# First sequence's Q and K parts moved SBUF to SBUF into the score operands, and V weighed in runs of 32 products instead of 16

## The chip, the cores and the metric

The kernel is one program on the eight cores of one Trainium2 chip. Each core computes the whole decoder for one sequence of the batch of eight, and the first layer's attention for all eight sequences, since the capacity rule of the first mixture of experts counts tokens over the whole batch. No data passes between cores. The metric is device time in microseconds of the slowest core; lower is better.

## What is computed

Input x is 8 sequences x 256 tokens x 128 features. Six layers are added to x in turn. The part that matters here is the second, an attention of 16 heads of width 8 with a bias from a distance matrix:

```python
x = x + _L0_attn_ref(_layernorm(x), ...)          # log-space recurrence ("rnn")
# _L0_xattn_ref(query=_layernorm(x), key_=ctx, value=ctx, distances, ...)
q = (query @ Wq.T + bq) * d ** (-0.5)
k = key_ @ Wk.T + bk
v = value @ Wv.T + bv
scores = jnp.einsum('bhqd,bhkd->bhqk', q, k)
scores = scores + (-jnp.log(distances + 1e-09) * jnp.abs(distance_scaling))[:, None]
attn = jax.nn.softmax(scores, axis=-1)
out = jnp.einsum('bhqk,bhkd->bhqd', attn, v)
x = x + out.reshape(b, sq, e) @ Wo.T + bo
x = x + _L0_ffn_ref(_layernorm(x), ...)           # 8 experts, top 2, with a capacity
x = x + _L1_attn_ref(_layernorm(x), ...)          # gated linear attention
x = x + _L1_xattn_ref(_layernorm(x), ctx, ...)    # mLSTM, 4 heads
x = x + _L1_ffn_ref(_layernorm(x), ...)           # 8 experts, top 2
```

## The kernel before

**Slots and units.** The eight sequences are eight slots, the core's own first (slot 0). A slot has 16 units; a unit is one half of the 256 queries (128) against all 256 keys, for two heads. Per unit TensorE makes two score products (`scores`, L1037), DVE adds the distance bias and finds the negative row maximum (L1572), ACT takes the exponential into `prob` (L787), TensorE transposes `prob` in four pieces into PSUM (`turn_probs`, L1056), ACT (or DVE, for the first two units of a slot) copies them to `pT` (L774, L1555), and TensorE multiplies them with V (`weigh`, L1078), V standing as 32 columns at a `tile_position`, so that four products use four column groups of the array. `weigh` handles two units (four heads) in one run: 8 products in the program, 16 matmul instructions on the chip, since a float32 product is two. Buffers form rings: `pT` has PT_RING = 5 units, `prob` and the biased scores four, PSUM two units for scores and two for transposes.

**Score operands.** Q and K are split into three bfloat16 parts each (`qk_p`: Q or K, part, 256 tokens, on 128 partitions that are feature d times head h), and all nine pairs of parts are stacked on 72 rows, so that one bfloat16 product gives a nearly exact one. `qr` holds, in each row block of eight features, the part of Q that belongs to that pair, `kr` the matching part of K: 72 rows x 16 heads x 256 tokens, two buffers for alternate slots. Features have to move from 128 partitions to 8 rows with 16 heads side by side, so the parts go through DRAM: `k_to_dram` and L534 or L497 write `qk_p` into `bounce_k` and `bounce_q`, and `spread` (L483) reads them back, 24 rows a transfer. For slot 0, K's parts go as soon as all three are cut (`k_cut`), Q's one by one (`q_cut`); Q is read back in two halves of the heads, and unit 0 waits for the first half. For later slots `bounce_qk` does both.

**What sets the order.** Each engine's program is written out by hand as a set of lanes (generators): opening, rnn(k), proj(k), attention, outcome(k) and so on. Each step yields a due time in slots, and `together` merges the lanes by due time. `OPENING_US` is the assumed start of attention: a step of the opening at u us has due time (u - OPENING_US) / SLOT_US. The steps of sequence 1's recurrence have a table in microseconds (`SECOND_RNN`), the other steps have constants with leads (`RNN_AHEAD`, `PROJ_AHEAD`; a more negative lead means a later step). Inside an engine the merged order is fixed; semaphores do the rest. TensorE's filler products on zeros (`keep_clock`, L911) stand in the opening and after attention.

**Queue.** All DMAs are issued by SyncE, in the order of its block: x and weights, distances, K's bounce of slot 0, x of sequence 2, Q's bounce, then the bounce of slot 1 and the weights of the experts in between. SyncE waits where a transfer's source isn't ready, and everything behind it waits too.

**Later layers.** `u36` and `umax_t` hold rows of the mLSTM gates; POOL clears them in the opening (`set_buffers`).

## Time and profile before

| | us |
|---|---|
| median of 3 runs (lowest, highest) | 342.02 (339.66, 342.51) |
| the profiled execution | 341.28 |
| its span on the slowest core (core 3) | 339.6 |
| spans of the eight cores | 334.3 to 339.6 |
| busy: TensorE / ACT / DVE / POOL | 310.0 / 244.5 / 234.8 / 69.6 |
| DMA traffic | 29.83 MB |

The span runs from the first to the last instruction of a core; the profiled execution's time is 1.7 us longer than it. Rows in the profile name an engine, a line of the kernel, an operation and its tiles (out<-in), a count, and times. PE is TensorE's multiplying, PEld its loading of weights, SPq the queue of SyncE in which DMAs are issued. "Idle before" is the idle time of an engine just ahead of an instruction, and the arrow names what ended it. The chain of waits is followed back from the last instruction to what released each step. PEclk is the clock granted to TensorE, as a share of 2.4 GHz; 0.5 is 1.2 GHz.

### The profile page before, as it was taken

The numbers are of one execution on the slowest core, as the hardware profiler recorded it, in microseconds if no ns is written. First come the engines' busy times: TensorE is split into PE (matmuls) and PEld (weight loads), VectorE is DVE, ScalarE is ACT, GpSimd is POOL, SyncE is SP. The second block draws the span as 40 slices with busy tenths as digits, with TensorE's granted clock in tenths as the row PEclk, the third lists the DMA queues.
The fourth block names the chain that finished last, engine by engine and source line by source line (L and its number), as shares of the span: only waits on it lengthen the run. The fifth ranks groups of instructions, "written<-read, shape, count | busy, mean of one in ns | idle before, by whom it ended". The sixth has DMA issues, their size and how long they took to land.

```text
span 339.6 us, 8399 instructions; the slowest of 8 cores (334.3 to 339.6 us)
## 1 busy us (share of the span) xinstructions
PE 310.0 (91%) x2821; PEld 249.4 (73%) x2821; DVE 234.8 (69%) x973; ACT 244.5 (72%) x560; POOL 69.6 (20%) x95
## 2 busy tenths in 40 slices
PE   1886898999999999999999999999988998979996
PEld 1776666777677887877887877788857786757996
DVE  2667468689989979989978987767646594543112
ACT  1784578999999899899999989988982231305441
POOL 4233050251250260233223113000000040120000
PEclk9999589999999999999999999999999999998999
DMA  7845116948338328606205304944040000000000
GB/s 175 256 116 134 52 53 154 288 116 202 97 84 182 95 66 152 143 3 152 54 1 140 66 1 111 215 129 126 2 125 2 0 0 2 0 0 2 2 2 15
DMA packets 26679, 29.83 MB, mean 88 GB/s; under 512 B 2876, under 2 KB 21700, under 8 KB 25428
## 3 DMA queue, kind: packets, MB, share of 16 engines
q1 hardware_dynamic: 26636, 29.29, 34.1%
q8 instruction: 23, 0.38, 0.4%
q14 instruction: 20, 0.16, 0.2%
HBM read 24.95 MB, written 4.33 MB: 86 GB/s over the span
## 4 chain that ended last, share of the span: by engine, by line
PE 60%; DVE 11%; ACT 8%; issue 8%; DMA 7%; SPq 2%; POOL 1%; DVEq 0%; POOLq 0%; ACTq 0%
PE bank L1056 12%; PE bank L1141 9%; PE bank L1078 7%; PE bank L924 5%; PE bank L1037 5%; PE bank L1327 5%; ACT prob L787 4%; PE bank L1160 3%; DMA kr<-bounce_k 2%; DMA bounce_k<-qk_p 2%; PE bank L933 2%; DMA rnn_pack<-in_rnn_pack 2%; ACT pT L774 2%; DVE mix L1572 2%; DVE mix L1413 1%
## 5 line engine op out<-in xcount | busy, mean ns | idle before, releaser
L787 ACT ACTIVATE prob<-mix,mneg 128x256 f32<-128x256 f32 x256 | 121.0, 514 | 8.9 <-DVE mneg L1572 8.7
L1572 DVE CUSTOM_DVE_ANT_0 mix<-bank,nb 128x256 f32<-128x256 f32 x256 | 97.1, 418 | 22.2 <-PE bank L1037 18.0
L1056 PE MATMUL bank<-rnn_pack,prob 128*128 128x128 f32 x512 | 81.7, 282 | 0.1
L1056 PEld LDWEIGHTS bank<-rnn_pack,prob 128*128 128x128 f32 x512 | 57.9, 143 | 15.1 <-issue 12.2
L774 ACT COPY pT<-bank 128x512 f32<-128x512 f32 x112 | 65.2, 582 | 4.8 <-PE bank L1056 4.4
L1037 PE MATMUL bank<-kr,qr 72*128 72x256 bf16 x256 | 50.0, 278 | 4.4 <-DMA qr<-bounce_q 3.0
L1078 PE MATMUL bank<-pT,v_pad 128*32 128x128 f32 x1024 | 41.3, 278 | 3.1 <-ACT pT L774 3.0
L1078 PEld LDWEIGHTS bank<-pT,v_pad 128*32 128x32 f32 x1024 | 24.4, 109 | 18.7 <-issue 10.7
L1037 PEld LDWEIGHTS bank<-kr,qr 72*128 72x128 bf16 x256 | 24.8, 101 | 12.0 <-DMA qr<-bounce_q 3.1
L924 PE MATMUL bank<-n_rnn_xnT,rnn_pack 128*128 128x256 f32 x96 | 30.4, 429 | 1.3 <-ACT n_rnn_xnT L703 1.3
L1141 PE MATMUL bank<-w_down,hid 128*128 128x128 f32 x256 | 31.2, 276 | 0.0
L1141 PEld LDWEIGHTS bank<-w_down,hid 128*128 128x128 f32 x256 | 30.2, 192 | 0.5
L911 PE MATMUL bank<-idle_zeros 128*128 128x256 f32 x120 | 28.6, 385 | 1.0 <-ACT y_exp L834 1.0
L911 PEld LDWEIGHTS bank<-idle_zeros 128*128 128x128 f32 x120 | 22.0, 190 | 4.2 <-ACT y_exp L834 1.1
L711 ACT ACTIVATE mix<-bank,b_rnn_half 128x256 f32<-128x256 f32 x48 | 21.0, 480 | 5.5 <-PE bank L924 5.0
L893 ACT ACTIVATE hid<-bank,later_pack 128x256 f32<-128x256 f32 x32 | 13.5, 472 | 13.2 <-PE bank L1327 13.0
L924 PEld LDWEIGHTS bank<-n_rnn_xnT,rnn_pack 128*128 128x128 f32 x96 | 18.0, 216 | 4.5 <-ACT n_rnn_xnT L703 2.4
L1572 DVE DVE_READ_ACCUMULATOR2_ANT mneg<- 128x1 f32 x256 | 21.2, 83 | 0.0
L1850 DVE SCALAR_TENSOR_TENSOR x_e<-bank,gate,x_e 128x128 f32<-128x128 f32 x16 | 4.9, 346 | 20.2 <-PE bank L1141 20.2
L631 POOL TENSOR_TENSOR mix<-mix,qk_p 128x512 f32<-128x512 f32 x7 | 8.2, 1164 | 50.0 <-DVE qk_p L1545 50.0
L703 ACT COPY n_rnn_xnT<-bank 128x256 f32<-128x256 f32 x10 | 3.8, 379 | 18.1 <-PE bank L916 18.1
L1327 PE MATMUL bank<-n_moe_xnT,w_up 128*128 128x256 f32 x64 | 16.7, 412 | 0.0
(269 smaller groups left out, 445.7 us busy)
## 6 DMA issues: line engine op xcount, KB each, us to landing
kr<-bounce_k SPq DMA_DIRECT2D x24, 192.0 KB
w_up<-in_w_up SPq DMA_DIRECT2D x8, 512.0 KB, 8.2
w_down<-in_w_down SPq DMA_DIRECT2D x8, 512.0 KB, 10.2
qr<-bounce_q SPq DMA_DIRECT2D x21, 192.0 KB
nb<-in_dist SPq DMA_DIRECT2D x8, 256.0 KB, 5.6
bounce_k<-qk_p SPq DMA_DIRECT2D x8, 192.0 KB, 2.9
bounce_q<-qk_p SPq DMA_DIRECT2D x7, 192.0 KB, 2.8
later_pack<-in_later_pack SPq DMA_DIRECT2D x1, 1028.5 KB
```

What stands on the lines that cost most here:

```text
L711: ins = nc.scalar.activation(dst[:, e], gate_bank(k, g)[:, e * S:(e + 1) * S], ACT.Tanh, bias=b_rnn_half[:, g * EH + e:g * EH + e + 1], sc ...
L774: nc.scalar.copy(pT[:, unit % PT_RING], bank[TURN + unit % 2][:]).then_inc(pT_act.sem, 1)
L787: last = nc.scalar.activation(prob[:, unit % PROB_RING, j], sc[:, unit % SC_RING, j], ACT.Exp, scale=-1.0, bias=mneg[:, k % 2, col:col + 1])
L893: last = nc.scalar.activation(hid[:, e % HID_RING, 2 * c2 + c], bank[2 * (e % 2) + c2][:, c * S:(c + 1) * S], ACT.Gelu, bias=b_up[:, f:f + 1])
L911: nc.tensor.matmul(bank[idle][:, 0:S], idle_zeros[:, 0:P], idle_zeros[:], start=True, stop=True)
L924: ins = nc.tensor.matmul(gate_bank(k, g)[:, half(e)], w_rnn[:, c * P:(c + 1) * P], n_rnn.xnT[:], start=True, stop=True)
L1037: last = nc.tensor.matmul(bank[SCORE + unit % 2][:, half(j)], qr[:, k % 2, h, tok(qt)], kr[:, k % 2, h, :], start=True, stop=True)
L1056: last = nc.tensor.transpose(bank[TURN + unit % 2][:, tok(NT * j + kt)], prob[:, unit % PROB_RING, j, tok(kt)], ident[:])
L1078: last = nc.tensor.matmul(bank[VALUE][g * GROUP:(g + 1) * GROUP, to:to + P], window, pT[:, unit % PT_RING, tok(NT * j + kt)], start=first, ...
L1141: last = nc.tensor.matmul(to[:, tok(n)], hid[:, e % HID_RING, c, tok(n)], w_down[:, e, c], start=(c == 0), stop=(c == FC - 1))
L1327: last = nc.tensor.matmul(bank[2 * (e % 2) + c2][:, half(c)], w_up[:, e, f:f + P], n_moe.xnT[:], start=True, stop=True)
L1572: last = nc.vector.tensor_tensor_reduce(sc[:, unit % SC_RING, j], bank[SCORE + unit % 2][:, j * S:(j + 1) * S], nb[:, k, qt], 1.0, BIG, AL ...
```

## The change

For slot 0, K and Q no longer go through DRAM. `place_rows` sends one part of Q or K straight from `qk_p` into the three row blocks of `qr` or `kr` that hold it, 8 rows a transfer; nine transfers for K and nine for Q, each three issued when their part is cut, all counted by one semaphore `first_qr`. Unit 0 waits for all 18. Slots 1 to 7 keep their bounce.

`weigh` handles four units (eight heads) in one run, 32 matmul instructions; it stands where every second run stood. `PT_RING` goes from 5 to 6, and `u36` and `umax_t` no longer have room of their own but lie in `attn` and `attnT`, so POOL clears them after the first layer's attention instead of in the opening. The assumed start of attention and the leads of sequences 1 and 2 are altered.

```diff
-QUADS = UNITS // 2
+OCTETS = UNITS // 4
-SC_RING, PROB_RING, PT_RING, V_RING = 4, 4, 5, 3
+SC_RING, PROB_RING, PT_RING, V_RING = 4, 4, 6, 3
-RNN_AHEAD = (None, None, -0.01)
-PROJ_AHEAD = (None, -0.10, -0.08)
-OPENING_US, SLOT_US = 33.5, 27.0
+RNN_AHEAD = (None, None, -0.11)
+PROJ_AHEAD = (None, -0.25, -0.08)
+OPENING_US, SLOT_US = 29.5, 27.0
...
-              0.99: 17.95, 0.97: 18.9}
+              0.99: 18.5, 0.97: 18.9}
...
+        umax_t = attnT
         umax = umax_t[0:MH, :]
-        u36 = sb("u36", [36, S])
+        u36 = attn[0:36].rearrange("p n h d -> p (n h d)")
...
+            def place_rows(dst, which, part):
+
+                for t in range(PARTS):
+                    n = t * PARTS + (part if which == 0 else (part - t) % PARTS)
+                    sp.dma_start(dst[n * HD:(n + 1) * HD, 0], qk_p[:, which, part]).then_inc(first_qr, 16)
...
-            sp.wait_ge(k_cut, PARTS)
-            k_to_dram(k_out)
+            for part in range(PARTS):
+                sp.wait_ge(k_cut, part + 1)
+                place_rows(kr, 1, part)
             load_ctx(2)
-            sp.wait_ge(k_out, 32)
-            spread(kr, bounce_k, 1, 0, first_qr[0])
             load_x(2)
             for part in range(PARTS):
                 sp.wait_ge(q_cut, part + 1)
-                sp.dma_start(bounce_q[part], qk_p[:, 0, part]).then_inc(q_out, 16)
-            sp.wait_ge(q_out, 16 * PARTS)
-            for i in range(2):
-                spread(qr, bounce_q, 0, 0, first_qr[i], i * H // 2, (i + 1) * H // 2)
+                place_rows(qr, 0, part)
...
+                pool.wait_ge(attn_y.sem, 1)
+                nc.gpsimd.memset(u36[:], 0.0).then_inc(rows_cleared, 1)
+                nc.gpsimd.memset(umax_t[:], 0.0).then_inc(rows_cleared, 1)
...
                     if unit >= PT_RING:
-                        act.wait_ge(pv_done.sem, (unit - PT_RING) // 2 + 1)
+                        act.wait_ge(pv_done.sem, (unit - PT_RING) // 4 + 1)
...
                     if unit == 0:
-                        pe.wait_ge(first_qr[0], 32 * PARTS)
-                    elif unit == H // 4:
-                        pe.wait_ge(first_qr[1], 16 * PARTS)
+                        pe.wait_ge(first_qr, 16 * 2 * PAIRS)
...
-                    wait_copied(2 * quad)
-                    wait_copied(2 * quad + 1)
+                    for n in range(4):
+                        wait_copied(4 * octet + n)
                     for kt in range(NT):
-                        for h in range(4 * t, 4 * t + 4):
+                        for h in range(8 * t, 8 * t + 8):
...
-                    if WEIGH_LAG < unit and (unit - WEIGH_LAG) % 2 == 1:
-                        weigh((unit - WEIGH_LAG) // 2)
+                    if WEIGH_LAG < unit and (unit - WEIGH_LAG) % 4 == 3:
+                        weigh((unit - WEIGH_LAG) // 4)
...
                 if k == 1:
-                    dve.wait_ge(k_out, 32)
-                    dve.wait_ge(q_out, 16 * PARTS)
+                    dve.wait_ge(first_qr, 16 * 2 * PAIRS)
```

On TensorE, at the end of the opening, this stood after the last filler products (`idle_zeros`): keys and values of sequence 1 (`ctxT_f`), then the scores of units 0 and 1 (`kr,qr`), the transposes of the two norms (`n_rnn_xn` of sequence 2, `n_att_xn` of sequence 1), and so on.

```order
L911 MATMUL bank<-idle_zeros 128x256 x3
L938 MATMUL bank<-ctxT_f,row_pack 128x256
L942 MATMUL bank<-row_pack,ctxT_f 128x128 x2
L1037 MATMUL bank<-kr,qr 128x256 x4
L916 MATMUL bank<-rnn_pack,n_rnn_xn 128x128 x2
L916 MATMUL bank<-rnn_pack,n_att_xn 128x128 x2
L1037 MATMUL bank<-kr,qr 128x256 x2
```

Of the change, at the same place:

```order
L910 MATMUL bank<-idle_zeros 128x256 x3
L1034 MATMUL bank<-kr,qr 128x256 x4
L937 MATMUL bank<-ctxT_f,row_pack 128x256
L941 MATMUL bank<-row_pack,ctxT_f 128x128 x2
L1034 MATMUL bank<-kr,qr 128x256 x2
L915 MATMUL bank<-rnn_pack,n_rnn_xn 128x128 x2
L1034 MATMUL bank<-kr,qr 128x256 x4
L915 MATMUL bank<-rnn_pack,n_att_xn 128x128 x2
```

The scores of units 0 and 1 moved ahead of the keys and values of sequence 1, and those of units 2 to 4 ahead of the transposes of `n_att_xn`.

On DVE, in slot 0, the two cuts of sequence 1's parts (`CAST qk_p<-mix 128x2x256`) stood between the bias steps of the units (each unit is two pairs of ISA rows); before, from the bias of unit 4 on, with the first cut just ahead of it:

```order
L1536 SCALAR_TENSOR_TENSOR logit_x<-bank,n_att_std,bowr 128x8 x2
L1545 CAST qk_p<-mix 128x2x256
L1555 COPY pT<-bank 128x512
L1572 ISA mix,mneg<-bank,nb 128x256
L1572 ISA mneg 128x1
L1572 ISA mix,mneg<-bank,nb 128x256
L1572 ISA mneg 128x1
L1555 COPY pT<-bank 128x512
```

Of the change, from the bias of unit 4 (after the copy of unit 0) to the first cut:

```order
L1551 COPY pT<-bank 128x512
L1568 ISA mix,mneg<-bank,nb 128x256
L1568 ISA mneg 128x1
L1568 ISA mix,mneg<-bank,nb 128x256
L1568 ISA mneg 128x1
L1551 COPY pT<-bank 128x512
L1568 ISA mix,mneg<-bank,nb 128x256
L1568 ISA mneg 128x1
L1568 ISA mix,mneg<-bank,nb 128x256
L1568 ISA mneg 128x1
L1533 SCALAR_TENSOR_TENSOR logit_x<-bank,n_att_std,bowr 128x8 x2
L1541 CAST qk_p<-mix 128x2x256
```

The first cut now follows the bias of unit 5 instead of unit 3; the second, not shown, that of unit 7 instead of unit 5.

On TensorE in slot 3, the runs of `weigh` (`pT,v_pad`; the order counts products of the program, two matmul instructions each) stood one to two units before:

```order
L1078 MATMUL bank<-pT,v_pad 32x128 x8
L1056 MATMUL bank<-rnn_pack,prob 128x128 x4
L1037 MATMUL bank<-kr,qr 128x256 x2
L924 MATMUL bank<-n_rnn_xnT,rnn_pack 128x256
L1056 MATMUL bank<-rnn_pack,prob 128x128 x4
L924 MATMUL bank<-n_rnn_xnT,rnn_pack 128x256
L1037 MATMUL bank<-kr,qr 128x256 x2
L1078 MATMUL bank<-pT,v_pad 32x128 x8
```

Of the change, from a run to the next:

```order
L1075 MATMUL bank<-pT,v_pad 32x128 x16
L1053 MATMUL bank<-rnn_pack,prob 128x128 x4
L1034 MATMUL bank<-kr,qr 128x256 x2
L923 MATMUL bank<-n_rnn_xnT,rnn_pack 128x256
L1053 MATMUL bank<-rnn_pack,prob 128x128 x4
L923 MATMUL bank<-n_rnn_xnT,rnn_pack 128x256
L1034 MATMUL bank<-kr,qr 128x256 x2
L1053 MATMUL bank<-rnn_pack,prob 128x128 x4
L1034 MATMUL bank<-kr,qr 128x256 x2
L1053 MATMUL bank<-rnn_pack,prob 128x128 x4
L923 MATMUL bank<-n_rnn_xnT,rnn_pack 128x256 x2
L1034 MATMUL bank<-kr,qr 128x256 x2
```

The second run of each pair moved up into the one behind it: four units of transposes and scores now stand between two runs.

## Rows read from the trace of the kernel before

**Rows 1.** Spans and mean granted TensorE clock of the cores.

```profile
core 0: 338.2 us, clock 0.980
...
core 3: 339.6 us, clock 0.980
```

**Rows 2.** Stretches: length, busy us of each engine, PEclk, DMA share, GB/s.

```profile
34.40:61.50 27.10, 24.10 (x196) 17.79 (x196) 19.02 (x89) 20.15 (x49) 7.13 (x8) 0.81 0.39 98
...
143.50:170.90 27.40, 27.08 (x293) 21.35 (x292) 25.62 (x116) 25.44 (x61) 7.32 (x9) 1.00 0.27 65
...
225.00:257.00 32.00, 30.43 (x351) 24.53 (x350) 17.55 (x75) 25.91 (x58) 0.22 (x1) 1.00 0.23 68
```

**Rows 3.** Chain of waits, core 3, 20 to 72 us: start, us, what.

```profile
26.14 4.27 DMA bounce_q<-qk_p
...
54.37 7.13 DMA kr<-bounce_k
```

**Rows 4.** Timeline of TensorE: start, us, what, idle before and what ended it.

```profile
29.11 1.46 PE L911 MATMUL bank<-idle_zeros 128*128 128x256 f32 x6
...
34.41 0.61 PE L1037 MATMUL bank<-kr,qr 72*128 72x256 bf16 x4 [2.96 <-DMA qr<-bounce_q]
...
61.54 0.39 PE L1037 MATMUL bank<-kr,qr 72*128 72x256 bf16 x2 [0.57 <-DMA kr<-bounce_k]
```

**Rows 5.** Timeline of POOL, DVE and SyncE's queue, 21 to 27 us.

```profile
21.61 0.64 POOL L605 TENSOR_TENSOR x_att<-x_in,att_pack 128x256 f32<-128x256 f32 x1 [0.71 <-DVE bo_rep L1467]
...
23.49 0.29 DVE L1472 CAST qk_p<-mix 128x256 bf16<-128x256 f32 x1 [1.99 <-ACT mix L741]
...
24.61 0.43 DVE L1477 TENSOR_TENSOR qk_p<-mix,qk_p 128x256 bf16<-128x256 f32 x1
...
25.20 1.37 SPq L534 DMA_DIRECT2D bounce_q<-qk_p  x3
```

**Rows 6.** Chain of waits, core 4, 28 to 60 us.

```profile
28.65 2.67 DMA qr<-bounce_q
```

**Rows 7.** Score products of cores 3, 4, 0: duration ns, first and last start.

```profile
L1037 PE MATMUL bank<-kr,qr x256: 269/274/421, 34.4 to 247.9; 72*128 72x256 bf16 x128
...
L1037 PE MATMUL bank<-kr,qr x256: 269/273/421, 31.4 to 244.4; 72*128 72x256 bf16 x128
...
L1037 PE MATMUL bank<-kr,qr x256: 268/273/422, 32.3 to 244.9; 72*128 72x256 bf16 x128
```

**Rows 8.** Timeline of DVE in slot 0: the cuts of sequence 1.

```profile
41.98 0.42 DVE L1545 CAST qk_p<-mix 128x512 bf16<-128x512 f32 x1
...
46.78 0.42 DVE L1548 CAST qk_p<-mix 128x512 bf16<-128x512 f32 x1
```

**Rows 9.** Chain of waits, core 3: transposes, a run, the transposes behind it.

```profile
61.93 0.44 PE bank L1056 x4
...
63.03 0.57 PE bank L1078 x16
63.60 0.59 PE bank L1056 x4
```

**Rows 10.** Waits, 61.5 to 250 us: us in total, times, longest.

```profile
PEld bank L1078 <- ACT pT L774: 4.6, 14, 0.7
ACT pT L774 <- PE bank L1056: 3.6, 8, 0.6
```

**Rows 11.** Timeline of POOL at the start of the later layers, and a memset.

```profile
3.41 0.30 POOL L579 MEMSET u<- 36x256 f32 x1
...
272.57 1.27 POOL L672 TENSOR_TENSOR mix<-mix 128x512 f32<-128x512 f32 x1 [6.48 <-ACT mix L857]
```

**Rows 12.** Stretches as in rows 2, for the DMA rate at their end.

```profile
17.00:19.60 2.60, 2.60 (x18) 2.39 (x17) 2.22 (x9) 2.57 (x4) 0.24 (x1) 1.00 0.37 117
62.60:65.40 2.80, 2.80 (x36) 2.30 (x34) 1.78 (x10) 2.80 (x8) 0.00 (x0) 1.00 1.04 355
157.50:163.00 5.50, 5.27 (x62) 4.04 (x61) 5.43 (x20) 5.19 (x14) 0.00 (x0) 1.00 0.77 171
```

More of the change, by code:

```diff
@@ L284, in decoder @@
         k_cut = ctx.enter_context(nc.semaphore("k_cut"))
-        k_out = ctx.enter_context(nc.semaphore("k_out"))
         q_cut = ctx.enter_context(nc.semaphore("q_cut"))
-        q_out = ctx.enter_context(nc.semaphore("q_out"))
-        first_qr = [ctx.enter_context(nc.semaphore(f"first_qr{i}")) for i in range(2)]
+        first_qr = ctx.enter_context(nc.semaphore("first_qr"))
         att_setup = ctx.enter_context(nc.semaphore("att_setup"))
@@ L491, in bounce_qk @@
                 sp.wait_ge(parts_ready.sem, k)
-                if k == 1:
-                    sp.wait_ge(first_qr[0], 32 * PARTS)
-                    sp.wait_ge(first_qr[1], 16 * PARTS)
-                else:
+                if k >= 2:
                     sp.wait_ge(qr_in.sem, qr_in.at(k - 2, qr_in.per))
@@ L578, in set_buffers @@
                 nc.gpsimd.memset(ctx_tok[:, :, :, MD:MD + 1], 1.0).then_inc(buffers_set, 1)
-                nc.gpsimd.memset(u36[:], 0.0).then_inc(buffers_set, 1)
-                nc.gpsimd.memset(umax_t[:], 0.0).then_inc(buffers_set, 1)
                 nc.gpsimd.memset(chosen[:], 0.0).then_inc(buffers_set, 1)
@@ L1057, in turn_probs, with weigh @@
                     last.then_inc(p_turned.sem, 1)
-                def weigh(quad):
-                    k, q = divmod(quad, QUADS)
-                    qt, t = divmod(q, H // 4)
+                def weigh(octet):
+                    k, q = divmod(octet, OCTETS)
+                    qt, t = divmod(q, H // 8)
                     if q == 0:
@@ L1282, in middle @@
                 yield 0.535
-                pe.wait_ge(buffers_set, BUFFERS)
+                pe.wait_ge(rows_cleared, 2)
                 for h in range(MH):
@@ L1553, in turned_copy @@
                     if unit >= PT_RING:
-                        dve.wait_ge(pv_done.sem, (unit - PT_RING) // 2 + 1)
+                        dve.wait_ge(pv_done.sem, (unit - PT_RING) // 4 + 1)
                     nc.vector.tensor_copy(pT[:, unit % PT_RING], bank[TURN + unit % 2][:]).then_inc(pT_dve.sem, 1)
```

13 lines of the change are left out of this document (7 added, 6 removed).

## Prediction, made before the changed kernel was run

> **What bounds the kernel now.** I read the spans of the eight cores first [rows 1], then the busy time by stage, the chain of waits, the stretch around the first scores, and the waits of the attention stage. The profiled execution took 341.28 us for a span of 339.6 on its slowest core, core 3. The median of the three runs is 342.02, 0.7 above it. I make the sum against 341.28 and add nothing for that difference.
>
> Attention has eight slots of 16 units. From slot 1's first scores at 61.54 to the last scores at 247.9 it is 186 us for seven slots, some 27 us each [rows 4, 7]. TensorE is what fills them: busy 27.08 us in a stretch of 27.4 that holds most of slot 3, against 25.44 for ACT and 25.62 for DVE [rows 2]. The next engine is thus less than 2 us a slot behind, and a saving on TensorE of more than that would not arrive.
>
> Ahead of that lies an opening bounded by transfers. The chain of waits holds Q's write to DRAM (4.27 us) and, for slot 1, the reading of K (7.13 us) [rows 3]. TensorE ends its filler products at 29.11 + 1.46 = 30.57, does the keys and values of sequence 1, then sits idle 2.96 us until the first scores at 34.41, released by the transfer of qr [rows 4].
>
> **The first scores.** Removed: two bounce writes and three reads for K, three writes and six reads for Q, with the two waits between writing and reading. Added: 18 transfers of 64 KB, nine for K and nine for Q. The first part of Q is cut at 23.49 + 0.29 = 23.8, the last at 24.61 + 0.43 = 25.0 [rows 5]. SyncE's queue issues three such transfers from qk_p in 1.37 us, 0.46 each [rows 5]. Nine from 23.8 on end at 23.8 + 9 x 0.46 = 27.9, so the last is issued at 27.5; the queue, not the cuts, is what is late. The load of x for sequence 2 now stands ahead of them and waits for x_att, which ends at 21.61 + 0.64 = 22.25 [rows 5]: no delay. K's nine take 4.1 us of queue from about 16.7 on and are through before that. How long a transfer from SBUF to SBUF takes to land no row shows. The nearest is core 4's last read into qr that counted: 2.67 us from issue to landing [rows 6]. With it the operands are there at 27.5 + 2.67 = 30.2, just inside the filler products. I take the scores at 30.6, 3.8 us earlier than 34.4. That is the lower bound, since TensorE itself isn't free sooner; the upper one is the first rival.
>
> What of it lasts? In the trace, cores differ in just this start: core 4 began its scores at 31.4 and core 0 at 32.3, and their last scores start at 244.4 and 244.9 where core 3's start at 247.9 [rows 7]. So 3.0 and 2.1 us earlier at the start were 3.5 and 3.0 at the end: a head start passes through all slots. Against that the order changes. Scores 0 and 1 now stand ahead of the keys and values of sequence 1, and the cuts of that sequence's Q and K on DVE come two units later. From the second cut (46.78 in core 3) to slot 1's first scores (61.54, as kr lands at 54.37 + 7.13 = 61.5) it is 14.8 us of POOL, writes and reads [rows 3, 4, 8], none of which the change touches. If the cut moves with the start it is at 43.0 and slot 1 starts at 57.8, 3.8 earlier. If the two units cost their full 2 x 27/16 = 3.4 us, slot 1 starts at 61.2, 0.3 earlier. TensorE's granted clock was 0.81 over slot 0 [rows 2], so part of it ran at the lower of its two levels, 1.2 GHz, after the idle stretch; with less idling ahead the units should run no slower. I take 3.3 us, between what cores 4 and 0 kept.
>
> **The products with V.** Today 64 runs (eight a slot) of 16 matmul instructions; afterwards 32 of 32. The number of products and their work stay. What changes is entering and leaving a run. Four transposes take 0.44 us where they follow other products, 0.11 each; a run of 16 takes 0.57 and the four transposes behind it 0.59 [rows 9]. Four products of 32 columns run abreast (16 in a row would be 1.76 us), so a run is four rounds of 0.11 = 0.44, and the overhead is 0.13 in it plus 0.15 behind it, 0.28 us. Each pair of runs joined saves 0.28: 32 pairs, 9.0 us at most, nothing at least. Slot 0 is bounded by data, so its four pairs give nothing; the 28 of slots 1 to 7 give 7.8, 1.1 us a slot, less than the 1.6 to 1.8 by which ACT and DVE trail TensorE in slot 3 [rows 2]. But part of ACT's and DVE's idle time is dependence and not room, so I take 0.8 of it: 6.3 us. In the last slots (225 to 257 us) TensorE is busy 30.43 of 32 and ACT 25.91 [rows 2], so there it should arrive whole.
>
> The longer run needs its four units copied; it comes as long after the last of them as before (unit n + 4), and with six buffers in place of five a copy waits for a run issued two units before, not three. I cost this at nothing: TensorE waited for copies 4.6 us in 14 waits over the attention stage, 0.7 at the longest [rows 10], and that lag is unchanged.
>
> **The rest.** Two memsets move from POOL's opening to the start of the later layers, where POOL sits idle 6.48 us ahead of its first multiplication [rows 11]; a memset of that size took 0.3 us, so 0.6 if that cover were gone. DVE's first cut for sequence 1 now waits for the landing of K and Q, about 30 us, and stands at 42 [rows 8]: free.
>
> **The slowest core.** The measure is the slowest of eight. From the last scores to the end core 3 takes 339.6 - 247.9 = 91.7 us, core 0 338.2 - 244.9 = 93.3 [rows 1, 7]. If the starts come together, the core with the longest tail decides. That is between 0 and 1.6 us; I take 0.8.
>
> Sum: 341.28 - 3.3 - 6.3 + 0.8 = 332.5 us.
>
> **The rivals.**
> Narrow transfers. Each new transfer writes 8 rows of SBUF, where the bounce reads write 24. Those reads run at 171 GB/s with nothing else issued, while loads into 128 rows reach 355 [rows 12]. If it is the rows that limit, one row takes 171/24 = 7.1 GB/s, eight take 57, and 65.5 KB need 1.15 us against 0.46 of issue. K's nine would start as the distance loads drain (117 GB/s left in 17 to 19.6 us [rows 12]), at about 18.5, and end at 28.9; Q's, behind them in the same queues, at 39.2. Half way, 0.7 us a transfer, Q's nine end at 18.5 + 18 x 0.7 = 31.1, a loss of 0.5 against my start; that is inside the likeliest case. Chance of the full price 0.19.
>
> The wait for slot 1. The two-unit delay is paid in full and slot 1 starts at 61.2: 341.3 - 0.3 - 6.3 + 0.8 = 335.5. Slot 1 did wait for its kr in core 3, 0.57 us [rows 4], which speaks for it; that cores 4 and 0 kept their head start speaks against. Chance 0.14.
>
> ACT and DVE set the pace of a slot already. Then shorter TensorE work buys nothing: 341.3 - 3.3 + 0.8 = 338.8. For it: three engines above 90% busy [rows 2]. Chance 0.08.
>
> The slower one: the run as an obstacle. The transposes and scores behind a run now wait four rounds, 0.44 us, longer. If ACT has less than that in hand when a run begins, it goes idle once per run, 28 x 0.44 = 12.3 us, and nothing is saved: 341.3 - 3.3 + 0.8 + 12.3 = 351. It decides from the point where ACT's stock falls below 0.44 us. Against it: two units of scores are issued ahead, and ACT waited for transposes 3.6 us in 8 waits only [rows 10]. Chance 0.07.
>
> **How the numbers follow.** The likeliest case keeps 0.52; it runs from 328 to 336. The range 328 to 341 takes in the slot-1 wait, the idle saving and half of the narrow transfers; outside are the slower rival (0.07), the upper half of the narrow transfers (0.08) and 0.04 below. About 1%, 3.4 us, is what a measurement of this kernel can tell from no change. Faster by more than that: 0.50 + 0.14 + 0.03 of the pace case + 0.04 of the narrow transfers = 0.71. Within 1%: 0.13 + 0.04 + 0.02 = 0.19. Slower: 0.07, and 0.03 for narrow transfers whose units also run slowly, 0.10.
>
> **What would show it.** First scores near 30.6 with no idle time ahead; above 36 the narrow transfers are true. Slot 1's first scores near 58. Runs of V of about 1.0 us, 32 of them, and slots of about 26.5 us; slots of 27.4 would mean ACT or DVE set the pace, longer ones with more waits of ACT for the transposes the obstacle. I am wrong if the transfers into 8 rows land late, or if the slots don't shorten.

## The result, and the profile after

The changed kernel takes 346.56 us (median of 4 runs, 343.32 to 347.93) against 342.26 for the kernel before; the ratio is 1.010, with a 95% interval of 1.005 to 1.015. The forecast was 332.5, faster. Executions in which one die was over 1% longer than the other at a lower clock, or that took over 1.5% longer than the fastest of the same kernel, are left out of this and of all later ratios. The profiled execution took 346.42 us, 5.1 more than the one of before.

The spans of the cores, to be read against [rows 1]: core 3 is again the slowest, and the cores now lie 10 us apart, where before it was 5.

```profile
core 0: 342.1 us, clock 0.975
...
core 3: 344.7 us, clock 0.970
...
core 6: 334.7 us, clock 0.984
```

Stretches by slot in core 3 (length, then busy us and instructions of TensorE, its weight loads, DVE, ACT and POOL, then the granted clock, the DMA share and GB/s). The first two lines are stretches of the opening, the others whole slots from first scores to first scores: 0, 1, 4, 6 and 7, counted from 0.

```profile
22.00:24.00 2.00, 1.54 (x9) 1.25 (x10) 0.11 (x2) 1.53 (x4) 1.79 (x3) 1.00 0.62 75
...
30.00:34.00 4.00, 1.17 (x6) 0.69 (x4) 1.70 (x10) 0.00 (x0) 0.73 (x1) 0.98 0.57 109
...
35.20:65.10 29.90, 23.03 (x187) 17.78 (x188) 21.07 (x97) 22.43 (x53) 8.54 (x10) 0.84 0.40 98
65.10:93.40 28.30, 26.41 (x276) 21.89 (x276) 20.53 (x94) 22.89 (x55) 7.92 (x9) 0.89 0.63 164
...
147.90:174.80 26.90, 26.41 (x294) 21.86 (x292) 25.11 (x117) 25.32 (x61) 7.31 (x9) 1.00 0.29 74
...
201.40:226.10 24.70, 22.85 (x271) 18.48 (x269) 17.82 (x83) 22.68 (x53) 4.05 (x4) 1.00 0.54 123
226.10:252.80 26.70, 25.71 (x298) 22.34 (x295) 18.08 (x75) 22.74 (x53) 0.22 (x1) 1.00 0.29 84
```

The same slots in the kernel before; its slot 0 stands in [rows 2]. (The stretch there that the prediction called slot 3 is slot 4 when counted from 0.)

```profile
61.50:87.30 25.80, 24.95 (x277) 19.49 (x278) 21.44 (x98) 24.11 (x59) 7.92 (x9) 1.00 0.72 199
...
142.70:170.30 27.60, 27.28 (x295) 21.54 (x294) 25.81 (x118) 25.58 (x60) 7.32 (x9) 1.00 0.27 67
...
197.60:222.10 24.50, 23.36 (x270) 18.32 (x268) 17.51 (x81) 23.00 (x53) 4.05 (x4) 1.00 0.55 132
222.10:247.90 25.80, 25.80 (x282) 21.58 (x279) 17.59 (x75) 22.21 (x51) 0.22 (x1) 1.00 0.23 69
```

Slot by slot this gives the whole loss of core 3: first scores 0.8 later (35.2 for 34.4), slot 0 2.8 longer (29.9 for 27.1), slot 1 2.5 longer (28.3 for 25.8), slots 2 to 7 together 1.2 shorter (93.4 to 252.8 for 87.3 to 247.9), the rest 0.2 longer (91.9 for 91.7). That is 5.1. So all of it is lost before slot 2 starts, and the fewer, longer runs of products with V give back little. Slot 1's granted clock fell from 1.00 to 0.89 and explains part of its growth; slot 0's does not explain its own, since it was 0.81 before [rows 2] and is 0.84 now.

TensorE's timeline around the first scores and around slot 1, answering to [rows 4]: the fillers end at 31.17, the idle time ahead of the first scores is 4.04 us where it was 2.96, and slot 1 waits 3.23 us for its K where it waited 0.57.

```profile
29.71 1.46 PE L910 MATMUL bank<-idle_zeros 128*128 128x256 f32 x6
35.21 1.04 PE L1034 MATMUL bank<-kr,qr 72*128 72x256 bf16 x4 [4.04 <-DMA qr<-qk_p]
...
65.07 0.61 PE L1034 MATMUL bank<-kr,qr 72*128 72x256 bf16 x2 [3.23 <-DMA kr<-bounce_k]
```

SyncE's queue: K's nine transfers and Q's nine. They take 6.0 us each, 0.66 a transfer.

```profile
17.66 6.01 SPq L488 DMA_DIRECT2D kr<-qk_p  x9
...
24.82 6.00 SPq L488 DMA_DIRECT2D qr<-qk_p  x9
```

The chain of waits of core 3 (start, us, what), first the two transfers that it holds around slot 0, answering to [rows 3], then two stretches of slot 7. In the chain of before, slot 7 was TensorE's work alone up to its last 0.6 us.

```profile
30.21 4.96 DMA qr<-qk_p
...
55.84 9.18 DMA kr<-bounce_k
...
233.70 0.45 PE bank L1053 x4
...
234.24 0.05 ACT prob L786
...
234.63 0.58 ACT pT L773
...
235.35 1.08 PE bank L1075 x32
...
243.36 0.22 PE bank L1034 x2
243.58 1.01 PE bank L1075 x32
244.59 0.59 PE bank L1053 x4
```

A run of 32 that doesn't wait takes 1.01 us and the four transposes behind it 0.59, where a run of 16 took 0.57 and the transposes 0.59 [rows 9].

DVE's timeline, the two cuts of sequence 1, answering to [rows 8]: 11.8 and 13.5 us behind the first scores, where it was 7.6 and 12.4.

```profile
46.96 0.42 DVE L1541 CAST qk_p<-mix 128x512 bf16<-128x512 f32 x1
...
48.67 0.42 DVE L1544 CAST qk_p<-mix 128x512 bf16<-128x512 f32 x1
```

Score products of cores 3, 4 and 0, answering to [rows 7]: first and last start.

```profile
L1034 PE MATMUL bank<-kr,qr x256: 269/274/421, 35.2 to 252.8; 72*128 72x256 bf16 x128
L1034 PE MATMUL bank<-kr,qr x256: 269/274/421, 31.9 to 247.1; 72*128 72x256 bf16 x128
L1034 PE MATMUL bank<-kr,qr x256: 269/274/421, 35.0 to 248.6; 72*128 72x256 bf16 x128
```

And POOL's timeline: the two moved memsets are hidden, as the multiplication behind them waits for ACT (5.99 us of idle time for 6.48 in [rows 11]).

```profile
271.17 0.30 POOL L663 MEMSET attn<- 36x256 f32 x1
271.43 0.30 POOL L664 MEMSET attnT<- 128x256 f32 x1
277.72 1.27 POOL L671 TENSOR_TENSOR mix<-mix 128x512 f32<-128x512 f32 x1 [5.99 <-ACT mix L856]
```

### The profile page after: what moved, and what is told of

Read it like the earlier page. It is cut to its first block, busy times and chain, and to the rows that moved or that the text cites. A ratio compares the mean times of both kernels' runs of the same rounds, so it can differ in the third digit from the quotient of the medians.

```text
span 344.7 us, 8400 instructions; the slowest of 8 cores (334.7 to 344.7 us)
## 1 busy us (share of the span) xinstructions
PE 306.5 (89%) x2821; PEld 254.0 (74%) x2821; DVE 232.1 (67%) x973; ACT 244.1 (71%) x560; POOL 69.6 (20%) x95
## 4 chain that ended last, share of the span: by engine, by line
PE 65%; DVE 10%; issue 7%; DMA 6%; ACT 6%; SPq 2%; POOL 2%; DVEq 0%; POOLq 0%; ACTq 0%
PE bank L1053 12%; PE bank L1075 8%; PE bank L1138 8%; PE bank L1034 6%; PE bank L923 5%; PE bank L1324 5%; PE bank L1157 4%; DMA kr<-bounce_k 3%; ACT prob L786 2%; PE bank L915 2%; PE bank L1108 2%; DVE mix L1568 2%; ACT pT L773 2%; DMA rnn_pack<-in_rnn_pack 2%; PE bank L932 2%
## 5 line engine op out<-in xcount | busy, mean ns | idle before, releaser
L1568 DVE CUSTOM_DVE_ANT_0 mix<-bank,nb 128x256 f32<-128x256 f32 x256 | 97.1, 417 | 26.5 <-PE bank L1034 18.9
L1053 PE MATMUL bank<-rnn_pack,prob 128*128 128x128 f32 x512 | 80.4, 280 | 3.4 <-ACT pT L773 3.2
L1053 PEld LDWEIGHTS bank<-rnn_pack,prob 128*128 128x128 f32 x512 | 59.6, 143 | 14.8 <-issue 6.7
L1034 PE MATMUL bank<-kr,qr 72*128 72x256 bf16 x256 | 51.2, 283 | 11.2 <-DMA qr<-qk_p 4.0
L1034 PEld LDWEIGHTS bank<-kr,qr 72*128 72x128 bf16 x256 | 24.1, 101 | 20.5 <-DVE mneg L1568 6.4
L1075 PE MATMUL bank<-pT,v_pad 128*32 128x128 f32 x1024 | 35.5, 280 | 3.4 <-ACT pT L773 3.1
L1075 PEld LDWEIGHTS bank<-pT,v_pad 128*32 128x32 f32 x1024 | 27.0, 111 | 12.0 <-ACT pT L773 6.6
L1138 PE MATMUL bank<-w_down,hid 128*128 128x128 f32 x256 | 31.1, 275 | 0.0
L1138 PEld LDWEIGHTS bank<-w_down,hid 128*128 128x128 f32 x256 | 30.2, 192 | 0.4
L910 PE MATMUL bank<-idle_zeros 128*128 128x256 f32 x120 | 28.6, 385 | 1.0 <-ACT y_exp L833 1.0
L892 ACT ACTIVATE hid<-bank,later_pack 128x256 f32<-128x256 f32 x32 | 13.4, 471 | 13.2 <-PE bank L1324 13.0
L1551 DVE COPY pT<-bank 128x512 f32<-128x512 f32 x16 | 11.0, 689 | 10.6 <-PE bank L1053 10.6
```

What stands on the lines that cost most here:

```text
L910: nc.tensor.matmul(bank[idle][:, 0:S], idle_zeros[:, 0:P], idle_zeros[:], start=True, stop=True)
L1034: last = nc.tensor.matmul(bank[SCORE + unit % 2][:, half(j)], qr[:, k % 2, h, tok(qt)], kr[:, k % 2, h, :], start=True, stop=True)
L1053: last = nc.tensor.transpose(bank[TURN + unit % 2][:, tok(NT * j + kt)], prob[:, unit % PROB_RING, j, tok(kt)], ident[:])
L1075: last = nc.tensor.matmul(bank[VALUE][g * GROUP:(g + 1) * GROUP, to:to + P], window, pT[:, unit % PT_RING, tok(NT * j + kt)], start=first, ...
L1138: last = nc.tensor.matmul(to[:, tok(n)], hid[:, e % HID_RING, c, tok(n)], w_down[:, e, c], start=(c == 0), stop=(c == FC - 1))
L1568: last = nc.vector.tensor_tensor_reduce(sc[:, unit % SC_RING, j], bank[SCORE + unit % 2][:, j * S:(j + 1) * S], nb[:, k, qt], 1.0, BIG, AL ...
```

## The experiments

The theory after the first look had three causes: the transfers into eight neighbouring rows are slow; the new tables of places put the cuts of sequence 1 later; the runs of 32 gain in the middle slots and give it back in the last. Each was taken apart from the others. The tables, which the diff shows, set where pieces of sequence 1's and 2's work stand among the units. "Old tables" means the three (`OPENING_US`, `RNN_AHEAD`, `PROJ_AHEAD`) taken back together; the one altered entry of `SECOND_RNN` stayed as the change has it, and what each of the three does alone was not tried. e9 and e10 ran on another chip than e1 to e8, so ratios are compared and not times: there the kernel before took 343.90 us (median), where it took 341.31 in the session of e1 to e4 and 342.12 in that of e5 to e8.

The table below is worked out from the traces of all eight cores: when the scores start, how long slot 0 takes, and on how many cores the granted clock fell to 0.5 between 48 and 70 us. For most cores that is a second fall, as an earlier one lies between 32 and 38 us; for two of e4's seven and the one of e6 it is the first. Each row but the ratio is one profiled execution. e3 and e7 are not in the table: their profiled executions were the longest of their runs.

| kernel | first scores, mean (range) | slot 0, mean | fall at 48 to 70 us, cores | ratio to before |
|---|---|---|---|---|
| before | 33.4 (31.4 to 35.2) | 26.6 | 0 | 1 |
| changed | 33.1 (31.9 to 35.2) | 28.8 | 7 | 1.010 |
| e1 runs of 32 alone | 33.1 (31.4 to 34.5) | 26.3 | 0 | 1.004 |
| e2 direct path and tables | 35.7 (30.5 to 39.0) | 27.8 | 4 | 1.017 |
| e4 changed, rows spaced | 31.3 (30.2 to 33.2) | 27.6 | 7 | 1.002 |
| e5 e4 with old tables | 31.2 (30.2 to 32.5) | 27.6 | 0 | 0.994 |
| e6 e5 with runs of 16 | 31.2 (30.2 to 32.7) | 27.7 | 1 | 0.994 |
| e8 e5, 16 in slots 6 and 7 | 32.1 (30.6 to 33.1) | 26.4 | 0 | 0.991 |
| e9 tables alone | 33.0 (32.2 to 34.2) | 28.7 | 6 | 1.007 |
| e10 e8 with fillers | 31.4 (29.9 to 32.3) | 25.2 | 0 | 0.985 |

### e1: the runs of 32 alone

```
-RNN_AHEAD = (None, None, -0.11)
-PROJ_AHEAD = (None, -0.25, -0.08)
-OPENING_US, SLOT_US = 29.5, 27.0
+RNN_AHEAD = (None, None, -0.01)
+PROJ_AHEAD = (None, -0.10, -0.08)
+OPENING_US, SLOT_US = 33.5, 27.0
...
-                place_rows(kr, 1, part)
+            k_to_dram(k_out)
+            spread(kr, bounce_k, 1, 0, first_qr[0])
```

> The runs of 32 products alone: the bounce through DRAM, its semaphores and the three tables of places are those of the kernel before. Theory (three causes): the runs of 32 save 0.5 to 0.8 us in each of slots 3 to 5 and give 0.2 and 0.9 back in slots 6 and 7 and 0.3 after the last scores; first scores at 31 to 35 us as before, slot 0 some 26.8 us; in all 0.5 to 1.5 us under the kernel before (ratio 0.996 to 0.999). Rival (the long run is the obstacle that makes the changed kernel slow): ratio 1.008 to 1.015, and slot 0 some 29 us here too.

(The diff is against the changed kernel, and leaves out Q's bounce and the semaphores.) Measured: 1.0036 (1.0001 to 1.0071), 342.09 us, so the small gain that the theory expected is missing. Slots 3 to 5 took 26.5, 27.0 and 26.5 us on every core, as expected, for 27.3, 27.5 and 27.3 before; slots 6 and 7 took 24.7 and 26.9 for 24.5 and 25.8. Slot 0 is no longer than before. The rival's 0.8 to 1.5% is not there: the long run alone can't explain the changed kernel's 1%. Its stretches in core 3 for slots 4 and 7:

```profile
142.00:169.00 27.00, 26.50 (x294) 21.92 (x293) 25.20 (x116) 25.46 (x61) 7.32 (x9) 1.00 0.33 74
...
220.20:247.10 26.90, 25.65 (x297) 22.33 (x295) 17.97 (x75) 22.72 (x53) 0.22 (x1) 1.00 0.21 59
```

In slot 4 TensorE is busy 0.8 us less than before and the slot is 0.6 shorter. In slot 7 it was busy 25.80 of 25.8 before; now it is busy 25.65 of 26.9, so 1.2 us of waiting are new.

### e2: the direct path and the tables, V in runs of 16

```
-                    if WEIGH_LAG < unit and (unit - WEIGH_LAG) % 4 == 3:
-                        weigh((unit - WEIGH_LAG) // 4)
+                    if WEIGH_LAG < unit and (unit - WEIGH_LAG) % 2 == 1:
+                        weigh((unit - WEIGH_LAG) // 2)
```

> The transfers from SBUF to SBUF alone, with the changed kernel's tables of places; V again in runs of 16, PT_RING 5. Theory (three causes): slot 0 some 29.5 us, slots 3 to 5 of 27.3 to 27.5, the last slot 25.8; in all 4.5 to 6 us over the kernel before (ratio 1.013 to 1.018), a little more than the changed kernel. Rival (the long run is the obstacle): no slower than the kernel before (ratio 0.995 to 1.002).

(The diff leaves out the body of `weigh` and `PT_RING`, which are those of the kernel before.) Measured: 1.0167 (1.0105 to 1.0230), 346.69 us, as the theory had it: the loss is there without the long runs. It does not lie where the theory put it: slot 0 took 27.8 us on average and not 29.5, and the first scores came at 35.7. They lie further apart than in the changed kernel's one profile, 30.5 to 39.0 on eight cores with the same program, so with the narrow transfers the start is also uncertain.

### e3: the changed kernel with the old tables

```
-RNN_AHEAD = (None, None, -0.11)
-PROJ_AHEAD = (None, -0.25, -0.08)
-OPENING_US, SLOT_US = 29.5, 27.0
+RNN_AHEAD = (None, None, -0.01)
+PROJ_AHEAD = (None, -0.10, -0.08)
+OPENING_US, SLOT_US = 33.5, 27.0
```

> The changed kernel with the three tables of the kernel before (opening 33.5 us, RNN_AHEAD -0.01, PROJ_AHEAD -0.10): the same transfers, the same runs of 32, only the places in the engines' programs. Theory (three causes): first scores as in the changed kernel (32 to 35 us), the first cut of sequence 1 again 7.5 to 8 us behind them in place of 9 to 13, slot 0 some 27 us in place of 29.5, total 341 to 343 (ratio 0.997 to 1.002). Rival (slot 0 is long because TensorE's clock falls after the idle time ahead of the first scores, whatever the order): slot 0 stays at 29 us or more and the ratio at 1.008 to 1.012.

Measured: 1.0069 (1.0021 to 1.0116). Slot 0 took 25.2 to 27.0 us on cores 4 to 7 and the first cut fell 7.6 to 7.8 us behind the first scores, both as the theory had it. But the total lies between the theory's range and the rival's, and its interval overlaps that of the changed kernel, so this run alone doesn't say how much of the loss the tables are. The cores show where the rest sits: over the executions compared, the mean span of the eight cores is 337.0 us, as in the kernel before (336.9), and the span of the slowest is 341.6 against 339.4. With the old tables the direct path into neighbouring rows neither gains nor loses on the average core; it spreads the cores (first scores from 31.3 to 39.2 in the profile), and the time is that of the slowest.

### e4: the same transfers into spaced rows

```
-                    sp.dma_start(dst[n * HD:(n + 1) * HD, 0], qk_p[:, which, part]).then_inc(first_qr, 16)
+                    sp.dma_start(dst[n:PAIRS * HD:PAIRS, 0], qk_p[:, which, part]).then_inc(first_qr, 16)
```

> The changed kernel with the 72 rows of the first slot's operands in another order: a pair of parts goes to rows n, n + 9, ..., n + 63 in place of 8n to 8n + 7. The same 18 transfers of 64 KB from the same queue in the same order; the sum over the rows is the same. Theory (eight neighbouring rows limit a transfer): the rate in 20 to 27 us rises from some 72 GB/s to 100 or more (as many as the queue issues: 64 KB each 0.66 us), the last part of Q lands within 2.5 us of its issue in place of 5, first scores at 31 to 32.5 us on every core, total 1.5 to 3 us under the changed kernel (ratio 1.001 to 1.006). Rival (SyncE's 0.66 us an issue, or packets of 512 bytes, is the limit): rate, landing and first scores as in the changed kernel (32 to 35 us), ratio 1.008 to 1.012.

Measured: 1.0015 (0.9980 to 1.0049), 341.60 us. One line takes nearly the whole loss away. Stretches of core 4 while K's transfers run, the first with the end of a load beside them, the second with them alone:

```profile
20.00:22.00 2.00, 2.00 (x12) 1.79 (x11) 1.36 (x7) 1.97 (x4) 0.67 (x1) 1.00 0.41 116
22.00:24.00 2.00, 1.10 (x6) 0.49 (x5) 0.88 (x5) 1.65 (x5) 0.99 (x3) 1.00 0.38 102
```

The changed kernel needed 0.62 of the DMA engines' time for 75 GB/s, this one 0.38 for 102: per byte the engines are held 0.45 as long (0.38/102 against 0.62/75). In the packet records a packet of 512 bytes took 60 to 71 ns at the median of each microsecond from 21 to 27 of the changed kernel's core 3, and 27 ns here. Now the queue's 0.66 us a transfer looks like the limit, which gives 65.5 KB / 0.66 us = 99 GB/s. In core 3 the last issue ends at 29.22 and the scores start 1.7 us later; all cores wait 1.0 to 1.3 us:

```profile
23.34 5.88 SPq L488 DMA_DIRECT2D qr<-qk_p  x9
```

```profile
30.89 0.61 PE L1034 MATMUL bank<-kr,qr 72*128 72x256 bf16 x4 [1.18 <-DMA qr<-qk_p]
```

### e5 and e6: spaced rows and the old tables, with runs of 32 and of 16

> The changed kernel with the rows of the first slot's operands spaced (n, n + 9, ...) and the three tables of places of the kernel before: two of the three suspected causes gone, the runs of 32 kept. Theory: first scores at 30 to 32 us with 1.0 to 1.3 us of idle time, slot 0 some 26 us and no second fall of the granted clock at 53 to 60 us, which the spaced rows alone showed on seven of eight cores; ratio 0.992 to 0.998. Rival (the order of places doesn't matter, since the start of slot 1 is bound elsewhere): the same as spaced rows alone, 0.999 to 1.004.

> As the run before, and V in runs of 16 again (PT_RING 5): the transfers from SBUF to SBUF alone, with their rows spaced and the tables of the kernel before. It tells what the direct path is worth without its two faults. Theory: slots 3 to 7 as before (27.3, 27.5, 27.3, 24.5, 25.8), a start 2 us earlier passed on to the end; ratio 0.992 to 0.996. If the runs of 32 bring nothing at all, this is equal to the run before within 0.2%; if they bring what slots 3 to 5 show (2 us) less what slots 6 and 7 give back (1.3 us) it is 0.2% slower than it.

Measured: e5 0.9944 (0.9913 to 0.9974), e6 0.9937 (0.9909 to 0.9965). The old tables are worth 0.7% on top of the spaced rows. In the one profiled execution slot 0 didn't shorten for it, against the expectation; what changed there is that no core's clock fell at 48 to 70 us. On cores 2 and 3, the two slowest, it fell later, at 86 to 92 us, and slot 2 took 29.5 and 30.2 us where other cores took 27.9 to 28.8. And the runs of 32 bring nothing that can be told: e5 and e6 are equal. The direct path itself, with neither fault, is worth 0.6%: its first scores come at 31.2 on average, 2.2 us ahead of before.

### e7: fillers ahead of the first scores of the changed kernel

```
                 yield open_at(27.5)
-                keep_clock(3, VALUE)
+                keep_clock(9, VALUE)
```

> The changed kernel with nine filler products in place of three at 27.5 us of the opening, on zeros into a bank not yet in use, so that TensorE is busy some 2.9 us longer ahead of the first scores. Theory that part of the loss is the granted clock (0.5 over 5 to 10 us from the first scores on): the idle time ahead of the first scores falls below 2 us, the clock stays at 1.0 there on several cores, slot 0 is 1 to 2 us shorter, ratio 1.003 to 1.007. Rival (slot 0 waits for the data of sequence 1, not for TensorE): the clock stays up, slot 0 doesn't shorten, ratio 1.009 to 1.013.

Inconclusive. Its six runs went from 342.73 to 350.28 us, and no ratio comes of them. The first scores lay at 32.5 to 37.6 in the profile, a spread of 5 us, in which an effect of 1 to 2 us on slot 0 can't be told.

### e8: runs of 32 in slots 0 to 5, of 16 in slots 6 and 7

```
+        def in_run(unit):
+            return 4 if unit // UNITS < OCTET_SLOTS else 2
...
-                    if WEIGH_LAG < unit and (unit - WEIGH_LAG) % 4 == 3:
-                        weigh((unit - WEIGH_LAG) // 4)
+                    done = unit - WEIGH_LAG + 1
+                    if done >= 2 and done % in_run(done - 1) == 0:
+                        weigh(done - in_run(done - 1))
```

> As the spaced rows with the tables of before, and V in runs of 32 in slots 0 to 5 alone, of 16 in slots 6 and 7. Theory (the long run pays where TensorE sets the pace and costs where it waits for ACT): slots 3 to 5 of 26.5, 27.0, 26.6, slot 6 of 24.5, the last of 25.6 to 25.8 in place of 26.7; 1 to 1.6 us under the run with 32 everywhere, ratio 0.987 to 0.994, faster than both kernels. Rival (the loss in slots 6 and 7 is only the gain handed back, since the end is set by something else): no faster than the run with 32 everywhere.

The rest is as in e5. Measured: 0.9907 (0.9874 to 0.9940), 338.22 us, against 0.9944 for e5; the intervals overlap. Slots 6 and 7 of core 3:

```profile
192.50:218.00 25.50, 23.91 (x288) 18.81 (x286) 18.57 (x85) 23.28 (x54) 4.04 (x4) 1.00 0.52 119
218.00:243.60 25.60, 25.60 (x282) 21.55 (x279) 17.43 (x73) 22.14 (x51) 0.22 (x1) 1.00 0.29 76
```

Slot 7 is full again, 25.60 of 25.6, as before; slot 6 took 25.5, longer than with either length of run, which wasn't expected and isn't explained. Together they save 0.3 us of the 1.1 that the runs of 32 cost there (24.7 + 26.7 in e5, 24.5 + 25.8 before). Slot 0 is shorter than in e5 (26.4 for 27.6), but it starts 0.9 later, so little is left of that. Where the rest of the lead over e5 comes from, if it is one, this run doesn't show; in its profile the clock fell at 85 us on one core, in e5's on two. On its cores 0 and 2 the clock didn't fall at all before 100 us, and their slot 0 took 24.6 and 23.6 us, where the six others took 25.4 to 28.5.

### e9: the tables alone

```
-RNN_AHEAD = (None, None, -0.01)
-PROJ_AHEAD = (None, -0.10, -0.08)
-OPENING_US, SLOT_US = 33.5, 27.0
+RNN_AHEAD = (None, None, -0.11)
+PROJ_AHEAD = (None, -0.25, -0.08)
+OPENING_US, SLOT_US = 29.5, 27.0
```

> The kernel before with nothing changed but the three tables of places (opening 29.5, RNN_AHEAD -0.11, PROJ_AHEAD -0.25), as the changed kernel has them. Theory (the places alone lengthen slot 0): the first cut of sequence 1 falls 10 us or more behind the first scores in place of 7.6, TensorE has a gap at 50 to 60 us after which the granted clock falls a second time, slot 0 is 28 to 29.5 us in place of 26.8; ratio 1.004 to 1.009. Rival (the places fit the bounce as well as the direct path): slot 0 of 26.5 to 27.2, ratio 0.998 to 1.003.

Measured: 1.0069 (1.0040 to 1.0098), on the kernel before with its bounce. Slot 0 is 2.1 us longer, and the granted clock fell a second time on six of eight cores. The two go together only in part: slot 0 took 27.0 and 27.2 us on the two cores without a second fall, 28.5 to 28.6 on the three where it came after slot 0 had ended, and 29.6 to 30.3 on the three where it came inside. Stretches of core 0, then TensorE's timeline where the gap ends:

```profile
52.00:54.00 2.00, 1.23 (x20) 0.82 (x20) 1.97 (x4) 1.36 (x4) 0.00 (x0) 1.00 0.44 111
54.00:56.00 2.00, 1.51 (x9) 1.50 (x10) 1.12 (x8) 1.54 (x4) 0.00 (x0) 0.71 0.75 172
56.00:58.00 2.00, 2.00 (x17) 1.51 (x20) 0.60 (x2) 1.12 (x3) 0.00 (x0) 0.50 0.94 203
```

```profile
54.49 0.39 PE L1037 MATMUL bank<-kr,qr 72*128 72x256 bf16 x2 [1.03 <-DVE mneg L1572]
```

The scores at 54.49 wait 1.03 us for DVE, and the clock falls within the next two microseconds. DVE is late with their bias because it worked on the recurrence of sequence 2 from 50.85 to 53.68. The changed kernel shows the same in core 1, with 1.63 us, and there a run of V that began on the slow clock took 1.35 us:

```profile
55.71 0.39 PE L1034 MATMUL bank<-kr,qr 72*128 72x256 bf16 x2 [1.63 <-DVE mneg L1568]
...
58.90 1.35 PE L1075 MATMUL bank<-pT,v_pad 128*32 128x128 f32 x32
```

The gap doesn't decide it alone. Core 0 of the kernel before waits as long in slot 0, and its clock stays at 1.00 from 42 us to the end of that slot:

```profile
50.55 1.13 PE L933 MATMUL bank<-wd_rnn,mix 128*128 128x128 f32 x8 [1.03 <-DVE mix L1513]
```

That the gap made the clock fall is thus argued from the order in time, and not shown.

### e10: e8 with fillers in slot 0's gaps

```
                 scores(0)
                 scores(1)
+                keep_clock(1, VALUE)
...
                 turn(0, bank[RNN], k)
+                if k == 1:
+                    keep_clock(1, VALUE)
...
                 turn(1, bank[PROJ], k)
+                if k == 1:
+                    keep_clock(1, VALUE)
...
-                keep_clock(3, VALUE)
+                keep_clock(4, VALUE)
```

> The spaced rows, the tables of before, V in runs of 32 in slots 0 to 5 and of 16 in 6 and 7, and now four single filler products on zeros in slot 0's first units, where TensorE waits for the norms, the projections and the first parts of Q (0.4 to 1.2 us each). Theory (part of slot 0 is lost to the granted clock, which fell to 0.5 for some 6 us from 36 us on in six of eight cores, though only 0.2 to 1.5 us of idle time lay ahead): the clock stays at 1.0 on more cores, those cores' slot 0 takes 24 to 25.5 us as the two undisturbed cores' did (24.6 and 23.6), ratio 0.983 to 0.989. Rival (slot 0 waits for the data of sequence 1, whatever the clock): 0.989 to 0.993, as without the fillers.

Three fillers stand in slot 0 and one more at the end of the opening. Measured: 0.9854 (0.9824 to 0.9883), 339.31 us for 343.90 of the kernel before on that chip: the best ratio of all, 1.5% under the kernel before. The granted clock stayed at 1.0 on all eight cores from 28 to 70 us, and slot 0 took 24.5 to 26.0 us. The other chip isn't what kept the clock up: e9 ran there too, and its clock fell in slot 0 on all eight cores. Stretches of core 3, first of this run, then of e5:

```profile
30.00:36.00 6.00, 5.04 (x31) 3.60 (x29) 4.29 (x24) 2.67 (x7) 2.08 (x3) 1.00 0.20 55
36.00:42.00 6.00, 4.95 (x32) 3.72 (x33) 4.51 (x19) 4.73 (x13) 1.20 (x2) 1.00 0.00 1
42.00:48.00 6.00, 4.25 (x56) 3.17 (x55) 4.82 (x18) 5.60 (x14) 3.84 (x4) 1.00 0.34 98
```

```profile
30.00:36.00 6.00, 4.04 (x22) 2.59 (x21) 4.95 (x25) 1.25 (x4) 2.08 (x3) 1.00 0.25 66
36.00:42.00 6.00, 5.96 (x23) 4.50 (x24) 3.27 (x16) 3.85 (x10) 1.16 (x1) 0.61 0.04 13
```

From 36 to 42 us e5's TensorE is busy 5.96 of 6 with 23 instructions at a clock of 0.61; with fillers it does 32 in 4.95. For most of those six microseconds slot 0 is bound by TensorE at its lower level, 1.2 GHz, and not by data. Its interval and that of e8 just overlap, and e8 ran on another chip, so the step from e8 is not beyond doubt by the times. The clock is clearer: it fell between 32 and 38 us on six of eight cores in e8, on eight in e5, and on none here.

## Why the prediction was wrong

Three steps failed: the first scores (the queue's pace and the landing), the start of slot 1 that rests on them and on the cuts, and the share of the saving on the products with V that arrives. The granted clock, which no term held, came on top.

**The parts.** From e6 on, one part after the other: the direct path with spaced rows and old tables 0.994; with runs of 32 0.994 (e5); with the new tables 1.002 (e4); with neighbouring rows 1.010, the changed kernel. Of 342 us that is a gain of 2.2, then costs of 0.2, 2.4 and 3.0. Such a chain adds up in any case; other orders test it. The tables cost the same 0.7% alone (e9, 1.007), but 0.3% where the rows are neighbours (e3 to the changed kernel), with intervals that overlap. The neighbouring rows cost 1.3% when e3 and e5 are compared. The runs of 32 go from 0.4% slower (e1, whose interval just excludes 1) to 0.6% faster (e2 to the changed kernel, whose intervals overlap). So the signs of the two costs are shown, and their sizes depend on what else is in the kernel.

In core 3's profile the sum fares like this: start, slot 0 and slot 1, forecast 3.3 us gained, lost 6.1; the products with V, forecast 6.3 gained, gained 1.2; the tail, forecast 0.8 lost, lost 0.2.

**First scores, forecast 30.6, measured 35.2 (mean of the cores 33.1).** The step that failed is the landing of Q's nine transfers, forecast 30.2 and measured 35.2. Of the 5.0 us, 1.0 is that the queue came to them at 24.82 and not 23.8: the first part of Q was cut 0.6 later, and the queue was still held by K's nine and the loads behind them. The queue was taken at 0.46 us a transfer, from a write to DRAM [rows 5]; these took 0.66, which is 1.7 more by the last. And the last was taken to land 2.67 us after issue [rows 6]; it took 4.96, 2.3 more. That the rows held it up is shown by e4, where the same nine, issued at the same pace, let the scores start 1.7 us after the last issue ended, and not 4.4. The narrow-transfers rival was right in its mechanism and too high in its price: by the packet records of core 3 Q's nine ran from 28 to 34.2, 0.7 us each and not 1.15, so the rival gave first scores at 39.3 where 35.2 came. By the prediction's own sign, scores above 36, it would have been missed. The price "half way, 0.7 us" was in the text, but inside the likeliest case, with a start at 31.1: it strung all 18 together from 18.5 on. K's nine alone lasted from 19.5 to 27, and two loads stood between them and Q's.
**Slot 1, forecast 3.3 us earlier, measured 3.5 later (61.54 to 65.07).** That is 6.8 us off in core 3, and 4.6 of it is the start: 0.8 later where 3.8 earlier was forecast. The rest is the term for the cuts. The prediction saw that they stand later and took the units in between at little, because "with less idling ahead the units should run no slower". There was more idling, 4.04 us for 2.96; the first cut moved from 7.6 to 11.8 us behind the first scores and the second, from which the prediction counted, from 12.4 to 13.5. The way from the second cut to slot 1, "none of which the change touches", took 16.4 us and not 14.8, as K's read took 9.18 for 7.13. Over the eight cores the second cut moved from 12.0 to 13.4 us on average and the way behind it from 14.6 to 15.4. Why the read took longer stays open; before, it already differed between cores (8.35 us in core 1). The rival of the slot-1 wait named this mechanism, and the cuts and the way behind them stayed under the 3.4 us it allowed; its 335.5 failed with the start and with the products with V.

**The clock, not forecast.** In the 3.23 us ahead of slot 1 core 3's clock fell, and slot 1 took 28.3 us for 25.8. With the new tables a fall at 48 to 70 us came on 7, 4, 7 and 6 of eight cores (changed, e2, e4, e9), with the old ones on none but one (before, e1, e5, e6, e8: one core of 40). That the tables bring it is shown by this; how much of slot 0's growth it is, beside the later cuts, is not separated. e10 indicates that even the first fall, which before has too, is worth removing.

**The products with V, forecast 6.3 us, measured about 1 in the profile and nothing in the times.** The price of a pair was right: two runs of 16 with their transposes took 2 x (0.57 + 0.59) = 2.32 us, one of 32 with a round of transposes between takes 1.01 + 0.44 + 0.59 = 2.04, so 0.28. The share that arrives was mis-sized: 0.8 of the saving was assumed, and in slots 2 to 7 under 0.2 of it came (1.2 us of 24 pairs x 0.28 = 6.7). Slots 3 to 5 kept 0.7 us each of 1.1; slots 6 and 7 gave back 0.2 and 0.9. That the saving "should arrive whole" in the last slots is the step that failed. The stretch of 225 to 257 us from which it was read holds 9 us behind the last scores at 247.9; slot 7 by itself had TensorE busy 25.80 of 25.8. With runs of 32 TensorE waits for ACT there: in the chain of after the run at 235.35 waits for the copy that ended at 235.21, and that one for an exponential. e8 shows that the run's length is the cause, as slot 7 is back at 25.6. That it is the obstacle of the slower rival is not shown: ACT's copies waited for transposes 0.8 us in slot 7, where before they waited 0.9. (A smaller slip: in slot 4 DVE trailed TensorE by 27.08 - 25.62 = 1.5 us and not by 1.8.)

**The rest.** The memsets cost nothing, as forecast. The waits of the runs for their copies, which the prediction put at nothing more, were 4.6 us in 13 waits from 61.5 to 250 us, for 4.6 in 14 [rows 10]: right for the stage as a whole, and not for slot 7. The slowest core's tail grew by 0.2, not 0.8.
